# First expert layer: weights of all 32 experts held in SBUF from the gate stage on, the products' standing weights copied by ScalarE

### Which function is being tuned?

```python
x = x + gnn0(layernorm(x))                       # graph layer
xf = layernorm(x)                                # second layer, from here
idx = argmax(xf @ router_w.T + router_b, -1)     # one of 32 experts per node
h = relu(einsum('nd,ndh->nh', xf, W1[idx]) + b1[idx])     # W1: 32 x 256 x 64
x = x + relu(einsum('nh,nhd->nd', h, W2[idx]) + b2[idx])  # W2: 32 x 64 x 256, to here
x = x + attention_over_edges(layernorm(x))
x = x + top2_of_8_experts(layernorm(x))          # hidden 1024
```

### What does the change do?

In the gate stage SyncE loads the weights of all 32 experts into an SBUF tensor of 128 x 32 x 385, in four DMAs of eight experts, ahead of its stores. In the expert stage SyncE has nothing left to do. ScalarE reads a tile's expert number into a register and copies that expert's W1 and b1 into one of two slots; TensorE takes W1 from the slot, reads the expert number itself and takes W2 from the held tensor at that offset. The unread product of each step is gone. The fourth layer shares the gate stage, with the new lines switched off (`m.wide`).

```diff
@@ -877,6 +877,10 @@
         m.back_dram = nc.dram_tensor(f"{m.name}_back_dram", (2 * N + 256 if m.wide else rows + SPARE * NT, D), F32,
                                      kind="Internal").ap()
         m.warm = c.enter_context(nc.sbuf_tensor(f"{m.name}_warm", [128, 512], BF16))
+        if not m.wide:
+
+            m.weights = sb("weights", [128, m.experts, m.cols])
+            m.weights_in = c.enter_context(count(nc, f"{m.name}_win"))
         gate_scores(nc, t, s, m)
         choose(nc, s, m)
         if m.wide:
@@ -927,6 +931,10 @@
 
             for k in range(RING):
                 sp.sem_inc(stored[k], 32)
+            if not m.wide:
+                come = t[m.name + "_w"].rearrange("(e p) f -> p e f", p=128)
+                for e in range(0, m.experts, 8):
+                    sp.dma_start(m.weights[:, e:e + 8, :], come[:, e:e + 8, :]).then_inc(m.weights_in, 16)
             stages(sp, NT, [(0, stores)])
             for k in range(RING):
                 sp.wait_ge(stored[k], (len(range(k, NT, RING)) + 1) * 32)
@@ -1234,33 +1242,20 @@
         sb = lambda name, shape, dt=F32: c.enter_context(nc.sbuf_tensor(f"{m.name}e_{name}", shape, dt))
         sem = lambda name: c.enter_context(count(nc, f"{m.name}e_{name}"))
         x_in = sb("x", [128, m.ring, D])
-        wts = sb("w", [128, m.ring, m.cols])
-        w1 = wts[:, :, 0:KC * m.hidden].rearrange("p s (k h) -> p s k h", k=KC)
-        w2 = wts[0:HR, :, m.at_w2:m.at_b1].rearrange("p s (b f) -> p s b f", b=HB)
-        b1 = wts[0:HP, :, m.at_b1:m.cols]
+        W1 = KC * m.hidden
+        w1_slot = sb("w1", [128, SLOTS, W1])
+        b1_slot = sb("b1", [HP, SLOTS, HB])
+        w1 = w1_slot[:, :, :].rearrange("p s (k h) -> p s k h", k=KC)
+        flat = m.weights[:, :, :].rearrange("p e f -> p (e f)")
         x_t = sb("xT", [128, SLOTS, KC, R])
         hid = sb("hid", [HR, SLOTS, HB, R])
         y = sb("y", [128, m.ring, SUB, D])
         x_ok = [sem(f"x{i}") for i in range(m.ring)]
-        loaded = [sem(f"ld{k}") for k in range(m.ring)]
         stored = [sem(f"st{k}") for k in range(m.ring)]
-        turned, copied, raised, bent, lowered, y_ok, ones_ok = (
-            sem(nm) for nm in ("tr", "cp", "up", "relu", "down", "y", "one"))
+        turned, copied, raised, bent, lowered, y_ok, ones_ok, taken = (
+            sem(nm) for nm in ("tr", "cp", "up", "relu", "down", "y", "one", "tk"))
         block = c.enter_context(nc.Block())
         y_tiles = m.back_dram[0:T * R, :].rearrange("(x r) f -> r x f", r=128)
-
-        @block.sync
-        def _(sp):
-            def loads(q, k):
-                e = sp.value_load(m.expert[0:1, ds(q, 1)], min_val=0, max_val=m.experts - 1)
-                sp.wait_ge(lowered, free(q))
-                sp.dma_start(wts[:, k, :], t[m.name + "_w"][ds(e * 128, 128), :]).then_inc(loaded[k], 16)
-
-            for q in range(m.ring):
-                loads(q, q)
-            with sp.Fori(1, T // m.ring) as j:
-                for k in range(m.ring):
-                    loads(j * m.ring + k, k)
 
         @block.gpsimd
         def _(pool):
@@ -1275,7 +1270,6 @@
         @block.tensor
         def _(pe):
             def turns(q, k, loop):
-                keep_awake(nc, s, m, 4)
                 pe.wait_ge(x_ok[k], (loop + 1) * 16)
                 pe.wait_ge(copied, free(q))
                 for kc in range(KC):
@@ -1284,24 +1278,25 @@
                 last.then_inc(turned, 1)
 
             def up(q, k, loop):
-                pe.wait_ge(loaded[k], (loop + 1) * 16)
+                pe.wait_ge(taken, q + 1)
                 pe.wait_ge(copied, done(q))
                 for b in range(HB):
                     ps = s.bank[2 + (k * HB + b) % HBANKS][0:HP, 0:R]
                     pe.wait_ge(bent, free(q * HB + b))
                     for kc in range(KC):
-                        last = nc.tensor.matmul(ps, w1[:, k, kc, b * HP:(b + 1) * HP], x_t[:, k % 2, kc, :],
+                        last = nc.tensor.matmul(ps, w1[:, k % 2, kc, b * HP:(b + 1) * HP], x_t[:, k % 2, kc, :],
                                                 start=(kc == 0), stop=(kc == KC - 1))
                     last.then_inc(raised, 1)
 
             def down(q, k, loop):
+                e = pe.value_load(m.expert[0:1, ds(q, 1)], min_val=0, max_val=m.experts - 1)
                 pe.wait_ge(y_ok, free(q) + m.ring - SLOTS)
                 for i in range(SUB):
                     ps = s.bank[6 + k % 2][:, i * D:(i + 1) * D]
                     for b in range(HB):
                         if i == 0:
                             pe.wait_ge(bent, done(q * HB + b, HBANKS))
-                        last = nc.tensor.matmul(ps, hid[:, k % 2, b, i * 128:(i + 1) * 128], w2[:, k, b, :],
+                        last = nc.tensor.matmul(ps, hid[:, k % 2, b, i * 128:(i + 1) * 128], flat[0:HR, ds(e * m.cols + m.at_w2 + b * D, D)],
                                                 start=(b == 0), stop=(b == HB - 1))
                 last.then_inc(lowered, 1)
 
@@ -1309,24 +1304,34 @@
             pe.sem_inc(raised, SLOTS * HB)
             pe.sem_inc(lowered, m.ring)
             pe.wait_ge(ones_ok, 1)
+            pe.wait_ge(m.weights_in, m.experts // 8 * 16)
             keep_awake(nc, s, m, 4, 10)
             stages(pe, T, [(2, turns), (1, up), (0, down)], m.ring)
 
         @block.scalar
         def _(act):
+            def takes(q, k, loop):
+
+                e = act.value_load(m.expert[0:1, ds(q, 1)], min_val=0, max_val=m.experts - 1)
+                act.wait_ge(raised, (q + 1) * HB)
+                act.wait_ge(bent, (q + 1) * HB)
+                nc.scalar.copy(w1_slot[:, k % 2, :], flat[:, ds(e * m.cols, W1)])
+                nc.scalar.copy(b1_slot[:, k % 2, :], flat[0:HP, ds(e * m.cols + m.at_b1, HB)]).then_inc(taken, 1)
+
             def bends(q, k, loop):
                 act.wait_ge(lowered, free(q) + m.ring - SLOTS)
                 for b in range(HB):
                     act.wait_ge(raised, done(q * HB + b, SLOTS * HB))
                     nc.scalar.activation(hid[0:HP, k % 2, b, :], s.bank[2 + (k * HB + b) % HBANKS][0:HP, 0:R], ACT.Relu,
-                                         bias=b1[:, k, b:b + 1]).then_inc(bent, 1)
+                                         bias=b1_slot[:, k % 2, b:b + 1]).then_inc(bent, 1)
 
             def stores(q, k, loop):
                 act.wait_ge(y_ok, done(q, m.ring))
                 act.dma_start(y_tiles[:, ds(q * SUB, SUB), :], y[:, k, :, :]).then_inc(stored[k], 16)
 
             act.sem_inc(bent, HBANKS)
-            stages(act, T, [(1, bends), (0, stores)], m.ring)
+            act.wait_ge(m.weights_in, m.experts // 8 * 16)
+            stages(act, T, [(2, takes), (1, bends), (0, stores)], m.ring)
             for k in range(m.ring):
                 act.wait_ge(stored[k], (T // m.ring + 1) * 16)
 

```

### What does the profiler show before the change?

One profiled execution on the slowest core, in us unless ns is written; L12 is line 12 of the kernel. 1 busy time (PEld: TensorE's weight loads), 2 busy tenths in 40 slices (PEclk: granted clock), 3 DMA queues, 4 the chain that ended last, 5 costly groups with the idle time before them and its releaser, 6 DMA issues. The chain is left out here.

```text
span 2175.9 us, 39365 instructions
## 1 busy us (share of the span) xinstructions
PE 1795.6 (83%) x9682; PEld 1349.6 (62%) x9694; DVE 1410.8 (65%) x2873; ACT 945.5 (43%) x2756; POOL 1155.7 (53%) x1193
## 2 busy tenths in 40 slices
PE   5099999584897496488999999999988499999991
PEld 3055444232375364256778777777766399999991
DVE  6255333231376555537888888888866688888884
ACT  0200000000012121136777777777733388989880
POOL 5776777777443164307777777777710134333310
PEclk9995999887899598797999999999999799999995
DMA  9994443243302196337777777777722176666646
GB/s 370 403 281 109 110 114 84 59 111 87 82 0 64 38 290 189 126 95 215 203 199 202 200 200 202 203 200 201 200 67 96 57 268 224 243 218 241 224 158 186
DMA packets 162220, 370.99 MB, mean 171 GB/s; under 512 B 66034, under 2 KB 101613, under 8 KB 146856
## 3 DMA queue, kind: packets, MB, share of 16 engines
q0 software_dynamic: 61376, 152.94, 24.6%
q1 hardware_dynamic: 71996, 150.67, 20.4%
q10 hardware_dynamic: 28700, 65.65, 11.3%
HBM read 285.13 MB, written 84.01 MB: 170 GB/s over the span
## 5 line engine op out<-in xcount | busy, mean ns | idle before, releaser
L374 POOL DMA_INDIRECT adj_dram<-ga_row,ga_to x416 | 398.6, 958 | 152.6 <-issue 118.0
L656 PE MATMUL bank<-ga_adj,h 125*128 125x512 f32 (+1 forms) x700 | 292.5, 568 | 72.4 <-issue 72.1
L544 DVE TENSOR_TENSOR sideT<-sideT,bank 128x512 f32<-128x512 f32 (+1 forms) x196 | 119.1, 619 | 256.2 <-PE bank L656 256.2
L1981 PE MATMUL bank<-af_wv,af_hot 128*125 128x264 f32 x928 | 254.7, 397 | 21.3 <-issue 15.4
L656 PEld LDWEIGHTS bank<-ga_adj,h 125*128 125x128 f32 x700 | 130.9, 197 | 225.0 <-issue 224.5
L796 ACT ACTIVATE gc_low<-gc_emb 125x512 f32<-125x512 f32 x25 | 15.8, 630 | 544.3 <-DVE gc_emb L731 544.3
L1468 PE MATMUL bank<-m1e_xT,m1e_w 128*128 128x256 f32 x1536 | 229.1, 286 | 0.1
L1487 PE MATMUL bank<-m1e_w,m1e_hid 128*128 128x256 f32 x1536 | 224.8, 283 | 0.0
L1947 POOL DMA_INDIRECT x<-kv_dram,step_src x180 | 181.4, 1008 | 59.1 <-issue 50.3
L1468 PEld LDWEIGHTS bank<-m1e_xT,m1e_w 128*128 128x128 f32 x1536 | 203.4, 193 | 0.4 <-ACT m1e_hid L1514 0.3
L1487 PEld LDWEIGHTS bank<-m1e_w,m1e_hid 128*128 128x128 f32 x1536 | 202.2, 192 | 0.0
(11 more groups left out here) (394 smaller groups left out, 3677.8 us busy)
## 6 DMA issues: line engine op xcount, KB each, us to landing
adj_dram<-zero SPq DMA_DIRECT2D x25, 1562.5 KB, 17.0
m1e_w2raw<-in_m_w SPq DMA_DIRECT2D x32, 1028.0 KB, 7.5
ga_adj<-adj_dram ACTq DMA_DIRECT2D x24, 1367.2 KB
h<-in_m_w SPq DMA_DIRECT2D x32, 1024.0 KB, 5.4
m0e_w<-in_m_w SPq DMA_DIRECT2D x56, 192.5 KB, 3.7
m_back_dram<-m0e_y ACTq DMA_DIRECT2D x56, 128.0 KB, 3.5
adj_dram<-ga_row,ga_to POOLq DMA_INDIRECT x416
kv_dram<-pq_kv SPq DMA_DIRECT2D x25, 224.0 KB
```

The costliest lines, as they stand in the source:

```text
L374: pool.indirect_dma_start(s.adj_dram, bass.IndirectOffsetOnAxis(to[:, b:b + 1], 0), total[:, b:b + 1], None).then_inc(landed[k], 16)
L544: v.tensor_tensor(here, here, bank, ALU.add).then_inc(added, 1)
L656: last = nc.tensor.matmul(s.bank[u % BANKS][:, 0:b - a], stat, adj[0:rows, j % SLOTS_A, a:b], start=(j == lo), stop=(j == hi - 1))
L1981: nc.tensor.matmul(s.bank[6 + q % 2][0:P, 0:AD], hot[:, q % HR, g, :], wv[:, q % WV, g, :, :].rearrange("p h e -> p (h e)"), start=(g == 0 ...
```

### How long did it take before?

| what | us |
|---|---|
| time before, median of 3 | 2177.63 (2175.09 to 2179.75) |
| the profiled execution: its own time / its span | 2177.59 / 2175.9 |
| SyncE's last DMA issue of the gate stage's start (L921), begins at | 677.93 |
| second products of the 56 tiles (L1304), first and last start | 760.2 and 850.0 |
| relu on ScalarE (L1321), one | 0.362 |
| SyncE's weight loads (L1257), first, second, third and fifth issue at | 752.4, 753.6, 754.7, 757.0 |
| issue of one of them | 0.34 to 0.40 |
| copy on ScalarE of 128x264 / 128x16 f32 elsewhere in the kernel | 0.38 / 0.21 |
| 800 to 840: TensorE busy / granted clock / DMA share / GB/s | 39.83 / 1.00 / 0.92 / 276 |
| 752 to 852: TensorE's waits for gathered rows / for weights | 1.7 / none listed |

### What was expected?

The prediction took the gate stage to be bound by small stores queued behind the weights (+16 us) and the expert step by ScalarE's added work (+3 us): 2177.6 + 16 + 3 = about 2196 us, range 2180 to 2208.

### Faster or slower?

New time over old: 1.0377, so slower.

The kernel became slower: 2257.91 us (median of 4 runs, 2253.82 to 2261.20) against 2176.36 us in the same comparison (4 runs, 2171.14 to 2179.75). The ratio is 1.0377, interval 1.0361 to 1.0394: 82 us more, where 19 had been forecast.

What follows compares the result with a forecast made beforehand.

Steps and rivals of the forecast that it cites:

- the small stores stand behind the weights: Gate stage: SyncE's queue works in order, so VectorE's fifth slot write moves from 684.58 to about 699.5, 15 us.
- what the idle time costs in clock: Gate stage: TensorE, idle during the wait, runs its 21 remaining tiles from a low clock, 1 or 2 us more.
- the expert stage at full clock: Expert stage: step about 1.7 us instead of 1.42, +4 us less 1 us of faster start, +3 in the total.
- a sum over the wrong loop: Expert stage: 1.42 us to ScalarE's store issue, plus 0.34, 0.7, 0.58, 0.36 and 0.1, gives 3.5 us until the product two tiles on.
- the product as dead work: Expert stage: leaving out the unread product saves its 0.21 us a step, at most 12 us over 56 steps.
- the vanished weight traffic was not what TensorE waited for: Expert stage: TensorE sets the step of 1.63 us, so the weight loads that vanish bring no gain; no size given.

### Why the prediction had the direction right and the size wrong

Measured 2257.9 us, forecast 2196 with a range of 2180 to 2208. The main cause of the 82 us is TensorE's clock in the expert stage, which fell in the gaps that a ring of waits through ScalarE made; the change closed that ring. With nothing changed but the issuer of the result stores, SyncE instead of ScalarE, the changed kernel took 2199.6 us instead of 2257.9, its expert stage 92.8 us instead of 152.6, with the granted clock at 1.00 instead of 0.50. All eight runs without the product in which ScalarE issued the stores had a lower mean granted clock over the whole kernel than the fourteen in which SyncE did: 0.879 to 0.880 against 0.906 to 0.908 with the weight loads ahead of the small stores, 0.887 to 0.889 against 0.915 to 0.923 behind them. The second cause is the queue in the gate stage: with the weight loads issued behind the small stores, and nothing else changed, that stage took 34.5 us instead of 59.1 and the kernel 2233.1 us.

**Right: the small stores stand behind the weights.** In the gate stage VectorE fills four slots and writes the first again only when it is stored. The prediction said that this fifth write would move by 15 us, because SyncE's small part of the store waits behind the weights in the queue; it moved by 16.1. The Trainium skill, "DMA: Bandwidth & Descriptors", section "Queues, rings and completion order", says that on each DMA engine the descriptors of one ring are consumed in ring order. The trace agrees: the fifth write waits 17.52 us for a store and comes at 703.12, after weights that were issued from 680.80 to 691.10, while ScalarE's queue moved its 448 KB of the same slots before 692. Part of the wait is not the queue's order but SyncE itself, which the prediction did not have: it could issue the first small store only at 691.51, when the four weight issues were done.

**Mis-sized: what the idle time costs in clock.** The prediction gave 1 or 2 us for TensorE running the 21 remaining tiles of the gate stage from a low clock. It measured 13 us (29.2 us of longer stage less 16.1). The clock had fallen from 1.00 to 0.50 during the idle time and stayed there for all 21 tiles, 1.5 us each instead of 1.0, though each still has an unread product of its own (the gate stage kept it) and TensorE is busy the whole time.

**Wrong: the expert stage at full clock, from a sum over the wrong loop.** The prediction forecast a step of about 1.7 us and +3 us for the stage; it was 2.57 us and +51 us. Two steps of the argument failed. First, it followed ScalarE's added work only to the relu and the second product two tiles on, and got 3.5 us for two steps (that is 1.75 us a step and some 7 us for the stage, not 1.7 and 4). The first product also waits, for the copies, and the ring through it is longer. It runs from a tile's second product through its result on VectorE, the store that ScalarE issues, ScalarE's register load and its copies to the first product three tiles on, and from there to the second product two tiles on. It took 3.97 us for two steps where the product was put back, the weight loads stood behind the small stores and the clock held at 1.00; of these, 0.80 us are the register load on ScalarE, for which the sum had 0.7, and 0.65 the first product and 0.41 TensorE's own register read, which it did not have. The mean step was 2.07 us there. Second, it asked what a longer step costs and not what its gaps do: it took the full clock for granted once the product was gone. TensorE stood idle for 0.85 and 0.46 us between its products at 793 to 795, and from 796 on the clock was at 0.50 for the remaining 135 us. From then on the ring no longer mattered: at 1.2 GHz TensorE alone needs 2.6 us a step.

**Half right: the product as dead work.** The prediction counted the unread product only as 0.21 us a step to be saved. That is a real saving: with the product alone left out of the kernel before, three of four runs took 2161 to 2163 us, against 2178.0, at a step of 1.42 us and full clock. The fourth took 2224.0 us at a lower mean granted clock (0.892, the others 0.918 to 0.920), which none of the 24 runs with the product did. In work with gaps the product buys time. Put back into the changed kernel it held the clock for some 50 us instead of 7, and the kernel took 2259.1 us, no better, since after the fall a step with it takes 3.02 us. With the weight loads also behind the small stores the same expert stage kept the full clock to its end in the profiled run; why it did there stays open.

**Right: the vanished weight traffic was not what TensorE waited for.** With the product left out and the clock at 1.00, a step takes 1.42 us in the kernel that still loads each tile's weights, at a DMA share of 0.99, and 1.48 us with the weights held and the result stores on SyncE, at a share of 0.64.

The sum as measured: gate stage +16.1 for the queue with SyncE's own issues and +13.1 for the clock, expert stage +51.1, together 80.3 of 82 us. The ring alone is worth some 21 us: with the product in place and the clock at 1.00 the expert stage took 122.8 us against 101.5. At the low clock, with the product left out, it took 152.6, another 30 us. Holding the weights bought nothing even with both causes gone: with the stores on SyncE and the weight loads behind the small stores the kernel took 2175.2 us, against 2176.8 before and 2162.6 for the kernel before with nothing but the product left out.

### What carries over to other kernels?

When an engine gets new work between others, follow the ring for every consumer of what it makes, and count what stands ahead of that work in its order; a wait for results at the head of it closes a ring, and giving the issue to an idle engine opens it. Price such a stage at both clocks: before taking out padding or adding a wait, ask if TensorE's work stays free of gaps, since a step of 1.4 to 1.5 us became one of 2.6. A bulk load must not be issued ahead of small transfers that a loop waits for, on the same queue.

### What did the runs show of the hardware that was not expected?

TensorE can be busy without a break in the profile and stay at the low clock: 110 of 110 us at 0.50 in the changed kernel, and 40 of 40 with the unread product put back. The level is not a matter of the instructions alone: two kernels with the same expert stage, gaps and unread product included, kept 1.00 for some 50 us and for the whole stage. The Trainium skill, "TensorE: Matmul & The Clock Gate", "Part 1: The HAM clock gate", says that a monitor sets the clock to 1.2 or 2.4 GHz by how busy the array has been, and names sustained activity as what releases it. The trace agrees on the two levels and on the fall after idling; the return did not come in these stretches, of f32 products alone and of f32 products with one bf16 product a step, though it came at the stage's start right behind back-to-back bf16 products (783.50 to 787.55; the clock 0.50 at 786 to 788, 0.77 at 788 to 790, 1.00 from 790), and here the measurement decides.

A register load from SBUF ahead of ScalarE's copy cost 0.80 us behind a DMA issue, and on TensorE 0.41 us where its order had been held up before it, and nothing visible in seven steps of eight where TensorE's row was full (with SyncE issuing the stores, first products at 821.02 and 822.45 and the second product between them at 821.60, the same distances as without register reads). In the eighth step, at the loop's turn, 0.35 us stood open before the second product (823.45). Issuing the four loads of 1540 KB held SyncE for 10.3 us when they stood ahead of the small stores and for 7.4 us behind them.
